# Attention, layernorm and a routed expert layer: choice of experts in three pieces, two stack loads moved, padding stores moved, scores issued ahead of maxima

**Profiler page.** How to read it: one execution, slowest core, us unless ns; L and a number is a source line. 1 busy time by engine, 2 the same in 40 slices (tenths; PEclk the granted TensorE clock), 3 DMA queues, 4 the chain that set the end, 5 groups by cost and what they waited for, 6 DMA issues and landing times.

```text
span 1074.8 us, 23478 instructions
## 1 busy us (share of the span) xinstructions
PE 885.3 (82%) x7527; PEld 455.5 (42%) x7527; DVE 732.5 (68%) x1788; ACT 614.5 (57%) x1371; POOL 547.2 (51%) x714
## 2 busy tenths in 40 slices
PE   3568888889898888898988988888799999999870
PEld 1233334344343443343443434432366556666540
DVE  2475768887878788868887788765365645557753
ACT  1115657566566575655765666557455545555865
POOL 3103333564646545646465465464365775557642
PEclk9857989999889899988998989888999999999985
DMA  4435259364463554635636445111322332226545
GB/s 111 100 76 128 88 117 263 111 158 128 114 142 123 132 144 118 155 106 125 150 124 137 124 115 142 58 62 57 104 82 67 85 105 83 80 73 185 159 125 156
DMA packets 123446, 126.71 MB, mean 118 GB/s; under 512 B 22940, under 2 KB 103330, under 8 KB 120256
## 3 DMA queue, kind: packets, MB, share of 16 engines
q1 hardware_dynamic: 110528, 83.11, 26.9%
q10 hardware_dynamic: 4096, 25.17, 12.3%
q0 software_dynamic: 8704, 16.93, 4.7%
HBM read 59.66 MB, written 65.75 MB: 117 GB/s over the span
## 4 chain that ended last, share of the span: by engine, by line
PE 50%; DVE 11%; DMA 11%; ACT 9%; POOL 8%; issue 7%; SPq 3%; ACTq 1%; DVEq 0%; POOLq 0%
PE attn L765 10%; PE maxs L888 9%; DVE part_max L1195 7%; PE maxs L713 5%; PE score L906 5%; ACT probs L972 4%; PE score L688 4%; PE misc L830 4%; POOL expert_rows L627 3%; DMA denom<-heads 3%; DMA heads<-heads_out 3%; POOL probs L584 2%; PE maxs L899 2%; PE misc L808 2%; DMA parts_k<-k_parts 2%
## 5 line engine op out<-in xcount | busy, mean ns | idle before, releaser
L972 ACT ACTIVATE probs<-score 128x512 f32<-128x512 f32 x640 | 364.3, 598 | 269.2 <-PE score L688 257.4
L1195 DVE TENSOR_REDUCE part_max<-maxs 128x8 f32<-128x1024 f32 x320 | 386.9, 1219 | 151.4 <-PE maxs L740 148.1
L584 POOL TENSOR_SCALAR_AFFINE_SELECT probs<-probs 128x512 f32<-128x512 f32 (+1 forms) x320 | 175.6, 549 | 337.1 <-ACT probs L972 335.3
L688 PE MATMUL score<-q_stack,k_stack 51*128 51x512 bf16 (+3 forms) x1024 | 255.5, 318 | 28.3 <-ACT probs L972 22.2
L713 PE MATMUL maxs<-k_stack,q_stack 48*128 48x512 bf16 (+3 forms) x1024 | 226.2, 325 | 48.1 <-DVE part_max L1195 33.8
L765 PE MATMUL attn<-probs,v_aug 128*32 128x512 f32 (+3 forms) x2048 | 215.1, 496 | 3.7 <-DVE heads_out L1304 2.1
L653 POOL DMA_INDIRECT expert_results<-q_stack,res_to x144 | 141.8, 985 | 104.6 <-issue 53.1
L713 PEld LDWEIGHTS maxs<-k_stack,q_stack 48*128 48x128 bf16 x1024 | 73.7, 98 | 213.8 <-issue 116.3
L738 PE MATMUL maxs<-ahead,rows_of 64*128 64x256 bf16 (+1 forms) x640 | 159.9, 270 | 0.0
L888 PE MATMUL maxs<-w,k_stack 128*128 x288 | 154.2, 618 | 1.1 <-ACT k_stack L1024 1.0
L627 POOL DMA_INDIRECT expert_rows<-image,row_i x128 | 126.2, 986 | 26.2 <-issue 25.0
(11 more groups left out here) (159 smaller groups left out, 1063.8 us busy)
## 6 DMA issues: line engine op xcount, KB each, us to landing
heads<-heads_out SPq DMA_DIRECT2D x64, 256.0 KB
q_stack<-parts_q ACTq DMA_DIRECT2D x32, 384.0 KB, 5.5
k_stack<-parts_k ACTq DMA_DIRECT2D x32, 384.0 KB, 6.6
rows<-expert_rows SPq DMA_DIRECT2D x144, 65.0 KB
probs<-expert_results SPq DMA_DIRECT2D x32, 256.0 KB, 3.5
parts_q<-q_parts SPq DMA_DIRECT2D x16, 384.0 KB, 2.5
parts_k<-k_parts SPq DMA_DIRECT2D x16, 384.0 KB, 2.5
x<-_attn_hidden_states_dram SPq DMA_DIRECT2D x16, 256.0 KB, 3.1
```

Of the source, the lines that this page charges most:

```text
L584: pool.affine_select(out=blocks, in_=blocks, compare_op=ALU.is_ge, fill=0.0, base=0, pattern=pattern, channel_multiplier=-1).then_inc(s_tr ...
L688: return pe.matmul(bank[:, c0:c0 + T - P * j], ks[lo:lo + R, HP * g + pr, P * j:P * j + P], qs[lo:lo + R, HP * g + pr, P * j:T], start=sta ...
L972: act.activation(probs[:, g % 2, k, :], score[:, k % 2], ACT.Exp).then_inc(s_exp, 1)
L1195: dve.tensor_reduce(part_max[:, kind, :, at:at + 4], maxs[:, (g * MB + m) % 2].rearrange("p c (i t) -> p c i t", t=P), AX.X, ALU.max)\
```

**Starting point.**

| what | value |
|---|---|
| time, median of 3 runs | 1074.1 us (1072.29 to 1075.88) |
| profiled execution, its own time | 1076.56 us |
| span of the profiled execution | 1074.8 us |
| granted TensorE clock, mean | 0.911 of full speed |
| PE (TensorE) busy | 885.3 us, 82% |
| DVE (VectorE) busy | 732.5 us, 68% |
| ACT (ScalarE) busy | 614.5 us, 57% |
| POOL (GpSimd) busy | 547.2 us, 51% |
| 400 to 500 us: PE, DVE, ACT, POOL busy | 86.64, 79.69, 61.89, 53.44 us |

**Computes.**

```python
Q = (hidden_states @ Wq.T).reshape(b, t, h, d)
latent_k = hidden_states @ Wk_down.T
latent_v = hidden_states @ Wv_down.T
q_lat = jnp.einsum('bthd,hdl->bthl', Q, q_to_latent)
logits = jnp.einsum('bthl,bsl->bhts', q_lat, latent_k) / math.sqrt(l)
logits = jnp.where(causal[None, None], logits, jnp.float32(-1e+30))
attn = jax.nn.softmax(logits, axis=-1)
ctx_lat = jnp.einsum('bhts,bsl->bhtl', attn, latent_v)
out = jnp.einsum('bhtl,hld->bthd', ctx_lat, v_up).reshape(b, t, h * d) @ Wout.T
x = _layernorm(x + out)                      # x1, then the expert layer:
logits = xt @ w_gate                         # eight experts
top_logits, sel = jax.lax.top_k(logits, 2)
probs = jax.nn.softmax(top_logits, axis=-1)
h = jax.nn.silu(jnp.einsum('td,edh->eth', xt, w1)) * jnp.einsum('td,edh->eth', xt, w3)
y = jnp.einsum('eth,ehd->etd', h, w2)        # the two chosen rows of y, weighted by probs
x = _layernorm(x + out)
```

**Modification.** On TensorE, `score_unit` is issued ahead of `max_bank` in each unit, so that the order is score, maxima, mask; `count_ranks` goes from (g, k) = (1, 9) to (2, 3). On ScalarE, the loads of the two stacks go from (1, 4) and (2, 0) to (1, 7) and (1, 9), and `make_odds` from (1, 8) to (2, 0). On VectorE, the three parts of the choice go from one slot to three, and ranks, rows, shares and the inverse of the denominators move behind them, each to a slot of its own. On GpSimd, the eight scatters of a batch begin at slot 14 of 20 in place of 12, so that the last two fall into the next step. On SyncE, the stores of the first chunk's padding go from the step of the last batch to the end of the step before.

```diff
@@ -477,10 +477,6 @@
                     load_heads(prev)
                     if b.exists:
                         store_recip(prev)
-                if b.num == B - 1:
-                    sp.wait_ge(s_padi, 1)
-                    for x in range(X):
-                        store_padding(0, x)
                 if b.exists:
                     store_heads(b, 0)
                     store_heads(b, 1)
@@ -491,6 +487,10 @@
                             at = HALF * e + MAX_ROW + p
                             sp.dma_start(q_stack[nxt.buf][at:at + 1].rearrange("o g (i t) -> o (g i) t", i=TT),
                                          max_parts[G * TT * e:G * TT * (e + 1), p, :]).then_inc(s_nmd[nxt.buf], 16)
+                if b.num == B - 2:
+                    sp.wait_ge(s_padi, 1)
+                    for x in range(X):
+                        store_padding(0, x)
 
             over_batches(sp, B, step)
 
@@ -524,6 +524,8 @@
                 store_out(b)
             for u in range(RB):
                 sp.wait_ge(s_o[u], 16 * len(range(u, B, RB)))
+
+        FIRST_SCATTER = 14
 
         @block.gpsimd
         def _(pool):
@@ -563,7 +565,7 @@
             ones_in_stack(pool, 0)
 
             def step(b):
-                prev, far, done = b.plus(-1), b.plus(2), b.plus(-2)
+                prev, far, done, late = b.plus(-1), b.plus(2), b.plus(-2), b.plus(-3)
                 if isinstance(b.num, int) and 0 < far.num < STACK:
                     ones_in_stack(pool, far.num)
 
@@ -583,9 +585,11 @@
                         wait_apart(pool, s_exp, exps(b, g, 2 * v + 1), s_passed_pool)
                         pool.affine_select(out=blocks, in_=blocks, compare_op=ALU.is_ge, fill=0.0, base=0,
                                            pattern=pattern, channel_multiplier=-1).then_inc(s_tri, 1)
-                    place = TRI * g + v - (TRI * QUADS - TT * TOP)
-                    if place >= 0 and done.exists:
-                        scatter(done, place)
+                    slot = TRI * g + v
+                    if slot >= FIRST_SCATTER and done.exists:
+                        scatter(done, slot - FIRST_SCATTER)
+                    if slot < TT * TOP - (TRI * QUADS - FIRST_SCATTER) and late.exists:
+                        scatter(late, TRI * QUADS - FIRST_SCATTER + slot)
 
                 def last_part(w):
 
@@ -837,7 +841,7 @@
                     transpose_x1(done)
                 if (g, k) == (1, 5) and done.exists:
                     gate_logits(done)
-                if (g, k) == (1, 9) and done.exists:
+                if (g, k) == (2, 3) and done.exists:
                     count_ranks(done)
                 if (g, k) == (3, 4) and nxt.exists:
                     pe.wait_ge(s_rm, nxt.num + 1)
@@ -859,11 +863,10 @@
                     pb, pg = (b, g - 1) if g else (b.plus(-1), QUADS - 1)
                     for k in range(EB):
                         small(b, g, k)
-                        if mb.exists:
-                            max_bank(mb, mg, k)
                         if b.exists:
                             score_unit(b, g, k)
                         if mb.exists:
+                            max_bank(mb, mg, k)
                             mask_bank(mb, mg, k)
                         if pb.exists and k in ATTEND_AT:
                             attend(pb, pg, ATTEND_AT.index(k))
@@ -992,8 +995,8 @@
                             before = far.plus(-1)
                             wait(act, s_pst[w][before.buf], PARTS * 16 * (before.round + 1))
                             act.activation(qk_parts[w][:, 0, :], misc[:], ACT.Copy).then_inc(s_hi, 1)
-                        if (g, k) in ((1, 4), (2, 0)) and far.exists:
-                            load_stack(far, g - 1)
+                        if (g, k) in ((1, 7), (1, 9)) and far.exists:
+                            load_stack(far, int(k == 9))
                         if ob.exists and k == 1 and og % 2 == 0:
                             act.wait_ge(s_pv, quad(ob, og) + 1)
                             if og == 0:
@@ -1006,7 +1009,7 @@
                             act.activation(max_parts[:, 0, :], misc[0:H * TT, 0:P], ACT.Copy, scale=-1.0).then_inc(s_nm0, 1)
                         if (g, k) == (1, 3) and done.exists:
                             copy_x1T(done)
-                        if (g, k) == (1, 8) and done.exists:
+                        if (g, k) == (2, 0) and done.exists:
                             make_odds(done)
                         if (g, k) == (0, 3) and done.exists:
 
@@ -1309,14 +1312,17 @@
                             dve.tensor_tensor(qk_rest[w][:], misc[:], qk_parts[w][:, 0, :], ALU.subtract).then_inc(s_rest, 1)
                         if (g, m) == (1, 2) and done.exists:
                             choose_largest(done)
+                        if (g, m) == (1, 3) and done.exists:
                             choose_index(done)
+                        if (g, m) == (1, 4) and done.exists:
                             choose_mark(done)
-                        if (g, m) == (2, 0) and done.exists:
+                        if (g, m) == (2, 1) and done.exists:
                             rank(done)
-                        if (g, m) == (2, 1) and done.exists:
+                        if (g, m) == (2, 2) and done.exists:
                             place_rows(done)
+                        if (g, m) == (2, 3) and done.exists:
                             place_shares(done)
-                        if (g, m) == (2, 2) and prev.exists:
+                        if (g, m) == (2, 4) and prev.exists:
                             invert_denominators(prev)
                         if (g, m) == (0, 2) and done.exists:
                             normalize_x1(done)
```

**Predicted.** The prediction took TensorE's order of issue in the attention steps as the bound. From 1074.1 us it took 13 off, put 8 on and took 5 off, with padding at nothing: 1064 us, range 1044 to 1086 us.

**After the run.** New time over old: 1.0195, so slower.

The changed kernel took 1094.6 us (median of 4 runs, 1089.31 to 1100.72) against 1073.55 us before (1072.29 to 1075.88): a ratio of 1.0195, with a 95% interval of 1.0132 to 1.0259. It is slower by some 2%, outside the range of 1044 to 1086 us. A ratio is taken over the fast executions alone, so that it can differ by some tenths of a percent from the quotient of the two medians.

A forecast was written before the change was run, and what follows sets the result against it.

The forecast's parts named there:

- choice, 13 us off: TensorE's ranks no longer right behind VectorE's choice: the 0.95 us wait a batch goes, over 14 steps, 13 us off.
- loads, 8 us on: ScalarE at (1, 9) waits for the last key-part store, then issues loads: next exp 0.6 us late, 14 times, 8 us on.
- order, 5 us off: TensorE's scores ahead of maxima: waits of 47.1 us in place of 61.0 us; a third of the difference, 5 us off.
- The way to the other side: TensorE's mask shares a half with the next score: 0.09 us a unit, 58 us, a third felt, near 1083 us; slower 0.26.

**Why the prediction was wrong.**

The prediction was 1064 us, from three terms: 13 us off for the choice, 8 us on for the loads, 5 us off for the order. The kernel took 1094.6 us, 1.0195 of before.

- **The main cause is where the change put small pieces of VectorE's work.** Ranks, rows, shares and the inverse of the denominators each got a slot of their own, up to (2, 4), the slot behind the last maxima reduction of quad 2. Three of them were then put sooner, the rows at (2, 1), the shares and the inverse at (2, 2), and nothing else was changed. The changed kernel took 0.9998 of before with this in place of 1.0195; with the loads in their old places it took 1.0008 in place of 1.0191; with both loads and order as before, 0.9891 in place of 1.0226. Behind (2, 0) to (2, 2) VectorE waits for TensorE's products anyway: in the kernel before it stands idle 0.7, 0.6 and 0.5 us a step, on average, ahead of units (2, 1), (2, 2) and (2, 3). Ahead of (2, 4) and of the first unit of quad 3 it is 0.05 and 0.1 us. There its maxima units follow one another, and what is put between them pushes back the row maxima and the units of quad 3. In the changed kernel the reduction of (2, 4) began 2.53 us behind that of (2, 3), and before 1.28 us (medians of twelve steps).
- **How this reaches TensorE depends on the loads.** With loads and order as before, TensorE's waits for VectorE's maxima were 40.2 us with the pieces late and 27.5 us with them sooner; with the new order and the loads in their old places, 17.9 and 8.1 us. In the changed kernel itself they are only 1.4 us, since at quad 3 the wait for the key stack ends later. With the pieces put sooner that wait fell from 34.8 to 16.4 us; the step from the one to the other was not traced.
- **The term "choice, 13 us off" was the step that failed.** It took the wait of TensorE for the mark of the choice (11.4 us in 12 steps) as the whole effect of the choice part, and as gone. That wait fell only to 6.2 us, and the choice part as the change makes it costs time: the scatters and the padding alone gave 0.9869 of before, and with the choice part on top 1.0226, some 38 us more by the two ratios, which come from two chips, in place of 13 less. Quad 1 did become 1.2 to 1.5 us shorter in each step, but the prediction never asked what the other pieces, moved behind it, would run into. With the pieces sooner the choice part comes to nothing: 0.9891 of before against 0.9869. With the loads in their old places ScalarE stood for the store of the key parts at (2, 0), where the second exp of quad 2 came 1.3 us later than before, and gave back most of what quad 1 had won.
- **The term "loads, 8 us on" had a wrong mechanism, and its size was nought.** The prediction had ScalarE stand at (1, 9) for the last store of the key parts, by a landing that had taken 7 us. With the query load no longer in front of it, that store lands sooner, 1.7 us (median of those of 128 KB) in place of 6.4 us, and in the step looked at ScalarE did not stand there. What came in its place is the load of the keys, 10.4 us to landing for 5.7 us, issued 1.3 us behind that of the queries and followed by the load of the numerators. TensorE then waits for it at quad 3, 28.4 us in 12 steps with the loads moved alone, and yet that kernel took 0.9989 of before (0.9958 to 1.0019): the new wait swallows what quad 2 had gained. With the new order the loads made no difference either (1.0195 for 1.0191, and 0.9998 for 1.0008). With the old order and the late pieces they won 1.3% (1.0093 for 1.0226), so the parts of this change do not simply add up.
- **The term "order, 5 us off" had the wrong sign.** With the pieces sooner and the loads in their old places, score ahead of maxima took the kernel from 0.9891 to 1.0008 of before, some 12 us. With late pieces it was 1.0% with the loads moved, and nothing that can be seen with the loads in their old places. The way to the other side that the prediction named exists: scores of one unit and the mask of the unit before lie in the same half of the rows. But its price of 0.09 us a unit was too high: the pairs of units measured below lose 0.02 to 0.05 us a pair. That its 19 us lie near the 12 us measured is in part luck.
- **The scatters and the padding were left out or put at nothing, and win 1.3%.** With them alone the kernel took 0.9869 of before, 14 us. The wait of TensorE for the normalized heads is a little shorter (6.4 us for 8.0), and quad 3 by 0.4 us in each step; this does not add up to 14 us, and the rest was not traced. Scatters and padding were not tried apart.
- **One reading was off without bearing on the sum.** The prediction gave a batch about 39 us; in the trace of before a step takes 43 us.

The loss of overlap is visible in the timeline of PE. Before, two units with products of 256 columns:

```profile
448.85 0.28 PE L713 MATMUL maxs<-k_stack,q_stack 48*128 48x256 bf16 x1
448.86 0.28 PE L688 MATMUL score<-q_stack,k_stack 51*128 51x256 bf16 x1
...
449.19 0.21 PE L740 MATMUL maxs<-ahead,rows_of 64*128 64x128 bf16 x1
449.20 0.27 PE L713 MATMUL maxs<-k_stack,q_stack 48*128 48x256 bf16 x1
...
449.56 0.42 PE L765 MATMUL attn<-probs,v_aug 128*32 128x128 f32 x8
```

And after:

```profile
408.76 0.28 PE L692 MATMUL score<-q_stack,k_stack 51*128 51x256 bf16 x1
408.76 0.28 PE L717 MATMUL maxs<-k_stack,q_stack 48*128 48x256 bf16 x1
...
409.10 0.21 PE L744 MATMUL maxs<-ahead,rows_of 64*128 64x128 bf16 x1
...
409.16 0.27 PE L692 MATMUL score<-q_stack,k_stack 51*128 51x256 bf16 x1
...
409.51 0.42 PE L769 MATMUL attn<-probs,v_aug 128*32 128x128 f32 x8
```

From the first product to the attend it is 0.71 us before and 0.75 us after, with nothing waited for in between. The loss comes again in the other pairs of this form, 64 of the 320 (medians 0.712 and 0.757 us); a pair with products of 384 and 128 columns, 128 of the 320, takes 0.713 us before and 0.729 us after (medians, at the full clock). For these two forms that makes an estimated 5 us in the whole kernel. The pairs with 512 columns nearly always contain a wait or an attend and could not be measured this way. So the lost overlap is shown, but it accounts for less than half of the 12 us, and the rest was not traced. The overlap itself agrees with the Trainium skill, "TensorEngine Tiling (Array Packing)", section "Key Properties", by which different tiles of the array can run products in parallel: the score and the maxima of one unit, in different halves, start together at 408.76 us.

Open remain three things. In the profiled executions 6.1 of the 12.8 us between after and before lie from the start of the last step to the first job of the experts (51.4 us for 45.3). TensorE ran 43.7 us of it at the lower of its two levels, 1.2 GHz, against 10.2 us before. The profile with scatters and padding alone has 10.7 us there and 43.8 us for the stretch; those of all other variants have 24.9 to 38.5 us, and 45.7 to 51.2 us for the stretch. What sets it off was not found. Second, part of the loss goes with a lower clock that no kept trace shows: the profiled execution of the changed kernel was its fastest (1089.31 us, granted clock 0.897), the other three took up to 1100.7 us at 0.878 to 0.884; with choice, scatters and padding changed alone it was 1093.2 us at 0.906 and 1101 to 1103 us at 0.878 to 0.883. And the three pieces were put sooner together: how much is the shares', how much the inverse's, and whether GpSimd's wait for the reciprocals (24.4 us in 13 steps with choice, scatters and padding changed alone) is felt at all, was not tried.

**What to carry to other kernels.**

Before small work is moved out of a crowded slot, look in the timeline at the slot it is moved to: a share of 80% busy is an average. In quad 2 the idle time of VectorE lay ahead of units (2, 1) to (2, 3), 0.5 to 0.7 us each, and next to none of it ahead of (2, 4). A wait that a change removes is worth its time only if the next thing in the loop isn't held by another, here the landing of a store or a stack. Where two streams run side by side in halves of TensorE's rows, each new order must be read for which neighbours fall into the same half.

**What the runs showed of the hardware.**

A small instruction of VectorE can last as long as one of GpSimd that it falls beside. The cast of 8 numbers a partition to uint32 has a median of 0.172 us before and 0.560 us after. In one step after, it ran from 410.43 to 410.99 us, and GpSimd's select was busy from 410.33 to 410.97:

```profile
410.33 0.64 POOL L586 TENSOR_SCALAR_AFFINE_SELECT probs<-probs 128x512 f32<-128x512 f32 x1 [0.66 <-ACT probs L975]
```

In thirteen of the sixteen steps after, the select had begun 0.1 us ahead of the cast, and the cast ended 0.02 to 0.03 us behind it. In six steps before, a select began 0.05 us behind the cast, and the cast took 0.17 us. With the pieces in their early slots the median is 0.172 us again. The Trainium skill, "GPSIMD Engine Reference", section "Specifications", says that GpSimd shares its interfaces to SBUF with VectorE and contends with some of its modes; the trace agrees for this cast. It makes the late slot an estimated 0.4 us dearer in each step, the difference of the two medians.

The landing time of a load depends on what is issued beside it: the same 384 KB of the key stack took 5.7 us (median) when issued some 7 us behind the query stack, and 10.4 us when issued 1.3 us behind it and ahead of the 256 KB of the numerators.
